# Sine products of three K blocks on GpSimd behind the cosines, with a new order of all steps

**Trace summary.** The page is one execution under the profiler, slowest core; times in us unless marked ns, Lnnn a source line. Parts: engine busy times, 40 slices in busy tenths (PEclk is TensorE's granted clock), DMA queues, the critical chain, the costliest instruction groups (busy, mean ns, idle before and its releaser), DMA issues.

```text
span 181.2 us, 3513 instructions; the slowest of 8 cores (177.4 to 181.2 us)
## 1 busy us (share of the span) xinstructions
PE 164.6 (91%) x1287; PEld 120.2 (66%) x1287; DVE 125.3 (69%) x254; ACT 95.2 (53%) x210; POOL 75.5 (42%) x78
## 2 busy tenths in 40 slices
PE   6654999999999999999899999989999999986692
PEld 2132888878867678767587667656677666875471
DVE  6389648987887555656598879876967854338853
ACT  2065655464443544326565747966979578532210
POOL 8553874735499402003645205182247022302420
PEclk9965589888899999999999999999999999999999
DMA  5999940655996179003866599998989620000003
GB/s 104 290 292 358 288 175 4 179 157 127 139 274 187 46 163 250 8 0 95 179 207 205 135 242 268 291 309 199 291 190 204 179 74 17 0 4 0 0 0 116
DMA packets 16944, 28.29 MB, mean 156 GB/s; under 512 B 1440, under 2 KB 8736, under 8 KB 16928
## 3 DMA queue, kind: packets, MB, share of 16 engines
q1 hardware_dynamic: 16928, 28.08, 58.4%
HBM read 18.90 MB, written 9.18 MB: 155 GB/s over the span
## 4 chain that ended last, share of the span: by engine, by line
PE 76%; DMA 9%; DVE 7%; ACT 2%; issue 2%; POOL 1%; SPq 1%; DVEq 0%; POOLq 0%
PE ps L991 33%; PE ps L1069 11%; PE ps L1043 11%; PE ps L1102 9%; DMA at_hl<-out_parts 6%; PE ps L1132 3%; DMA v_all<-x 3%; PE ps L1000 2%; PE ps L1077 2%; PE ps L1046 2%; DVE small L776 1%; DVE rec L863 1%; ACT v_all L645 1%; POOL small L566 1%; DVE xT L791 1%
## 5 line engine op out<-in xcount | busy, mean ns | idle before, releaser
L702 ACT ACTIVATE probs<-ps 128x384 f32<-128x384 f32 (+3 forms) x88 | 42.6, 524 | 29.0 <-PE ps L1077 16.8
L833 DVE TENSOR_REDUCE max_parts<-ps 128x1 f32<-128x512 f32 x64 | 35.8, 584 | 10.4 <-PE ps L1043 7.0
L991 PE MATMUL ps<-xT,w_hl 128*128 128x512 f32 (+1 forms) x144 | 35.7, 384 | 0.1
L1043 PE MATMUL ps<-k_high,q_diag 128*128 128x512 f32 (+2 forms) x96 | 34.7, 396 | 0.8 <-DVE max_parts L833 0.7
L1069 PE MATMUL ps<-query_stack,key_stack 128*128 128x512 f32 (+7 forms) x128 | 34.4, 355 | 0.5 <-ACT probs L702 0.5
L991 PEld LDWEIGHTS ps<-xT,w_hl 128*128 128x128 f32 x144 | 25.7, 204 | 3.8 <-issue 0.2
L991 PE MATMUL ps<-w_hl,xT 128*128 128x512 f32 x96 | 26.9, 411 | 0.0
L1069 PEld LDWEIGHTS ps<-query_stack,key_stack 128*128 128x128 f32 x128 | 22.3, 195 | 2.1 <-issue 0.9
L580 POOL TENSOR_TENSOR rot<-rot,tables 128x512 f32<-128x512 f32 (+1 forms) x9 | 12.8, 1426 | 24.1 <-DVE swapped L800 24.1
L831 DVE TENSOR_REDUCE neg_max<-ps 128x1 f32<-128x128 f32 (+3 forms) x32 | 14.9, 484 | 11.3 <-PE ps L1046 11.2
L1043 PEld LDWEIGHTS ps<-k_high,q_diag 128*128 128x128 f32 x96 | 18.3, 195 | 5.7 <-DVE max_parts L833 2.8
(11 more groups left out here) (102 smaller groups left out, 229.8 us busy)
## 6 DMA issues: line engine op xcount, KB each, us to landing
key_stack<-k_parts SPq DMA_DIRECT2D x8, 768.0 KB, 7.6
k_parts<-k_high SPq DMA_DIRECT2D x16, 256.0 KB, 4.6
v_all<-x SPq DMA_DIRECT2D x4, 512.0 KB, 8.0
k_parts<-low SPq DMA_DIRECT2D x8, 256.0 KB, 4.3
query_stack<-q_parts SPq DMA_DIRECT2D x16, 96.0 KB, 4.1
probs<-wv SPq DMA_DIRECT2D x1, 1024.0 KB, 12.3
q_parts<-q_high SPq DMA_DIRECT2D x8, 128.0 KB, 2.3
raw_end<-wo SPq DMA_DIRECT2D x1, 1024.0 KB, 7.4
```

The lines of the kernel that those rows point to most:

```text
L702: nc.scalar.activation(probs_of[b % 2][:, probs_at(u):probs_at(u) + cols], score_bank(g, u)[:, 0:cols], ACT.Exp, scale=SCALE).then_inc(exp ...
L833: nc.vector.tensor_reduce(max_parts[:, i - NB // 2, a:a + 1], src, AX.X, ALU.max).then_inc(max_read, 1)
L991: done = mm(out_ap, stationary(a), moving(b), start=first and p == 0, stop=last_of_group and p == 2)
L1043: last = mm(bank, q_diag[:, g % 2, i].rearrange("p h q -> p (h q)"), k_high[:, g // 2 % 2, a * CHUNK:a * CHUNK + n], start=True, stop=not ...
```

**Old kernel.**

- measured, median of 3: 184.94 us (184.8 to 186.32)
- the profiled execution's own time: 182.97 us
- its span, slowest core: 181.2 us
- PE busy: 164.6 us, 91%
- VectorE (DVE) busy: 125.3 us, 69%
- ScalarE (ACT) busy: 95.2 us, 53%
- GpSimd (POOL) busy: 75.5 us, 42%
- chain that ended last: PE 76%, DMA 9%, DVE 7%

**Reference program.**

```python
x = x + attn(layernorm(x))
x = x + ffn(layernorm(x))
# attn: q, k, v = x @ wq, x @ wk, x @ wv; rotary on q and k:
#   o0 = x0 * cos - x1 * sin;  o1 = x0 * sin + x1 * cos
#   out = softmax(causal(q @ k.T / 4)) @ v;  return out @ wo
# ffn: xf @ W_base.T + b_base + 2 * top-2-of-8 routed rank-16 products (A_stack, B_stack)
```

**Patch.** For the K items from the fourth rotary item on (blocks 1, 2 and 3, six halves) the product of `swapped` with the sines is issued by GpSimd, in program order with the cosines. The sines of Q and of K's block 0 stay on VectorE. PLAN is a new list; of its differences the parts named later:

```diff
-    stats 0; stats 1; rstd 0; norm_even 0; rstd 1; T 0; norm_odd 0; T 1; W K 0; T_high 0; norm_even 1; T_high 1; T_low 0; stats 2;
+    stats 0; stats 1; rstd 0; W K 0; norm_even 0; rstd 1; W_low K 0; T 0; norm_odd 0; T 1; T_high 0; T_high 1; norm_even 1;
...
-    reduce 4 2 0; reduce 4 3 0; reduce 4 4 0; reduce 4 4 1; low Q 3 0; keep 1; load 4; fetch 0; fetch 1; cosine K 3 0; exp 2 3;
+    S 2 4; sine K 3 0; reduce 4 2 0; reduce 4 3 0; reduce 4 4 0; reduce 4 4 1; low Q 3 0; load 4; keep 1; fetch 0; cosine K 3 0;
...
-    reduce 4 6 0; reduce 4 6 1; add K 3 0; swap K 3 1; cosine K 3 1; PV 2 1; sine K 3 1; reduce 4 7 0; PV 2 2; M 5 0 0; M 5 1 0;
+    reduce 4 5 0; reduce 4 5 1; reduce 4 6 0; add K 3 0; reduce 4 6 1; reduce 4 7 0; reduce 4 7 1; swap K 3 1; sine K 3 1;
+    cosine K 3 1; PV 2 1; PV 2 2; S 3 0; M 5 0 0; S 3 1; M 5 1 0; M 5 2 0; S 3 2; S 3 3; M 5 3 0; M 5 4 0; reduce 5 0 0;
+    reduce 5 1 0; reduce 5 2 0; reduce 5 3 0; add K 3 1; reduce 5 4 0; rows 4; PV 2 3; S 3 4; S 3 5; M 5 4 1; round 4;
...
-    reduce 5 3 0; reduce 5 4 0; PV 2 3; rows 4; M 5 4 1; S 3 4; S 3 5; reduce 5 4 1; round 4; gather 0; fetch 2; high K 3 0;
+    reduce 5 4 1; gather 0; fetch 1; fetch 2; exp 3 0; exp 3 1; exp 3 2; WT 0; exp 3 3; diagonal 6 1; O 2 0 2; exp 3 4; PV 3 0;
...
-    S 3 8; S 3 9; S 3 10; M 5 7 0; diagonal 6 1; exp 3 5; exp 3 6; diagonal 6 2; exp 3 7; reduce 5 5 0; reduce 5 5 1; invert 0 0;
-    reduce 5 6 0; reduce 5 6 1; reduce 5 7 0; M 5 7 1; S 4 0; S 4 1; reduce 5 7 1; high K 3 1; diagonal 6 3; WT 2; exp 3 8;
+    high K 3 1; exp 3 7; reduce 5 5 0; reduce 5 5 1; reduce 5 6 0; reduce 5 6 1; S 4 0; S 4 1; invert 0 0; reduce 5 7 0;
+    reduce 5 7 1; invert 0 1; divide 0 0 2; diagonal 6 2; WT 2; diagonal 6 3; exp 3 8; exp 3 9; diagonal 7 0; exp 3 10; exp 4 0;
...
+            def times_sine(kind, d, c):
+                r, n = turn_of[kind, d, c], width(kind)
+                other = swapped[:, 0:n]
+                pool.wait_ge(swap_done, r + 1)
+                nc.gpsimd.tensor_tensor(blocks(other, kind), blocks(other, kind), table(1, kind, c), ALU.mult).then_inc(sine_done, 1)
+
...
+                elif step[0] == "sine" and turn_of[step[1:]] >= COSINES_ON_DVE and step[1] == "K":
+                    times_sine(*step[1:])
...
-                elif step[0] == "sine":
+                elif step[0] == "sine" and not (turn_of[step[1:]] >= COSINES_ON_DVE and step[1] == "K"):
                     times_sine(*step[1:])
```

More of the change, by code:

```diff
@@ L113 @@
 PLAN = """
-    stats 0; stats 1; rstd 0; norm_even 0; rstd 1; T 0; norm_odd 0; T 1; W K 0; T_high 0; norm_even 1; T_high 1; T_low 0; stats 2;
-    T_low 1; norm_odd 1; T 2; W_low K 0; rstd 2; norm_odd 2; stats 3; norm_even 2; W Q 0; T_high 2; rstd 3; W_low Q 0; T_low 2;
-    T 3; T_high 3; T_low 3; T 4; norm_even 3; T_high 4; W V 0; T 5; K 0 0 0; K 0 0 1; T 6; K 0 0 2; K 0 0 3; W_low V 0; W V 1;
-    T_high 5; T_high 6; W V 2; W V 3; W_low V 1; T_low 4; norm_odd 3; T_low 5; W_low V 2; T 7; V 0 0; read K 0 0; T_high 7; V 0 1;
@@ L118 @@
[L118 to L145, removed]
@@ L146 @@
-    M 4 0 0; K 3 0 3; PV 1 2; low K 2 1; keep 0; cosine Q 3 0; add Q 3 0; reduce 3 7 1; rows 3; PV 1 3; M 4 1 0; K 3 1 0; S 2 0;
-    S 2 1; M 4 2 0; S 2 2; M 4 3 0; S 2 3; K 3 1 1; high Q 3 0; read K 3 0; O 1 0 2; exp 2 0; exp 2 1; diagonal 5 0; exp 2 2;
-    reduce 4 0 0; swap K 3 0; round 3; reduce 4 1 0; M 4 4 0; M 4 4 1; S 2 4; K 3 1 2; M 4 5 0; K 3 1 3; M 4 5 1; sine K 3 0;
-    reduce 4 2 0; reduce 4 3 0; reduce 4 4 0; reduce 4 4 1; low Q 3 0; keep 1; load 4; fetch 0; fetch 1; cosine K 3 0; exp 2 3;
@@ L150 @@
-    S 2 5; S 2 6; M 4 6 0; M 4 6 1; S 2 7; PV 2 0; M 4 7 0; S 2 8; M 4 7 1; S 2 9; S 2 10; diagonal 5 1; diagonal 5 2; exp 2 4;
-    exp 2 5; exp 2 6; read K 3 1; exp 2 7; exp 2 8; diagonal 5 3; exp 2 9; diagonal 6 0; exp 2 10; reduce 4 5 0; reduce 4 5 1;
-    reduce 4 6 0; reduce 4 6 1; add K 3 0; swap K 3 1; cosine K 3 1; PV 2 1; sine K 3 1; reduce 4 7 0; PV 2 2; M 5 0 0; M 5 1 0;
-    S 3 0; S 3 1; M 5 2 0; S 3 2; reduce 4 7 1; S 3 3; M 5 3 0; M 5 4 0; reduce 5 0 0; add K 3 1; reduce 5 1 0; reduce 5 2 0;
@@ L154 @@
-    reduce 5 3 0; reduce 5 4 0; PV 2 3; rows 4; M 5 4 1; S 3 4; S 3 5; reduce 5 4 1; round 4; gather 0; fetch 2; high K 3 0;
-    exp 3 0; exp 3 1; WT 0; WT 1; exp 3 2; exp 3 3; O 2 0 2; exp 3 4; S 3 6; M 5 5 0; M 5 5 1; S 3 7; PV 3 0; M 5 6 0; M 5 6 1;
-    S 3 8; S 3 9; S 3 10; M 5 7 0; diagonal 6 1; exp 3 5; exp 3 6; diagonal 6 2; exp 3 7; reduce 5 5 0; reduce 5 5 1; invert 0 0;
-    reduce 5 6 0; reduce 5 6 1; reduce 5 7 0; M 5 7 1; S 4 0; S 4 1; reduce 5 7 1; high K 3 1; diagonal 6 3; WT 2; exp 3 8;
@@ L158 @@
[L158 to L165, removed]
@@ L166 @@
-    WT_low 4; WT_low 5; S 5 4; S 5 5; M 7 4 0; M 7 4 1; reduce 7 4 0; reduce 7 4 1; PV 5 0; M 7 5 0; S 5 6; S 5 7; M 7 5 1; S 5 8;
-    M 7 6 0; S 5 9; M 7 6 1; S 5 10; WT 6; exp 5 4; exp 5 5; WT 7; exp 5 6; exp 5 7; exp 5 8; exp 5 9; reduce 7 5 0; reduce 7 5 1;
-    reduce 7 6 0; round 6; reduce 7 6 1; M 7 7 0; PV 5 1; PV 5 2; M 7 7 1; S 6 0; reduce 7 7 0; reduce 7 7 1; S 6 1; exp 5 10;
-    S 6 2; PV 5 3; rows 7; round 7; invert 1 0; invert 1 1; divide 1 0 2; S 6 3; S 6 4; exp 6 0; exp 6 1; exp 6 2; O 5 0 2;
@@ L170 @@
-    keep 5; gather 2; S 6 5; WO 0 0 2; S 6 6; S 6 7; invert 2 0; exp 6 3; exp 6 4; exp 6 5; exp 6 6; WT 8; exp 6 7;
-    att_high 1 0 2; WT_low 6; WT_low 7; att_low 1 0 2; S 7 0; S 7 1; PV 6 0; PV 6 1; S 7 2; S 7 3; S 7 4; WO 1 0 2; S 7 5;
-    invert 2 1; divide 2 0 2; exp 7 0; exp 7 1; O 6 0 1; exp 7 2; WT 9; exp 7 3; exp 7 4; S 7 6; S 7 7; exp 7 5; exp 7 6; exp 7 7;
-    att_high 2 0 2; WT_low 8; att_low 2 0 2; WT_low 9; PV 7 0; PV 7 1; S 6 8; S 6 9; S 6 10; O 7 0 1; exp 6 8; exp 6 9; exp 6 10;
@@ L174 @@
-    SEL 3 0 1; S 7 8; PV 6 2; PV 6 3; invert 3 0; divide 3 0 1; WO 2 0 2; S 7 9; S 7 10; exp 7 8; att_high 3 0 1; exp 7 9;
-    exp 7 10; O 6 1 2; att_low 3 0 1; WO 3 0 1; PV 7 2; x1 0; PV 7 3; stats3 0; rstd3 0; O 7 1 2; SEL 3 1 2; xn 0; XT 0;
-    invert 3 1; divide 3 1 2; XT_high 0; att_high 3 1 2; att_low 3 1 2; XT_low 0; WO 3 1 2; x1 1; route 0; top_two 0; stats3 1;
-    xn 1; weigh 0; mix 0; BASE 0 0; BASE 0 1; XT 1; BASE 0 2; BASE 0 3; HT 0; rstd3 1; XT_high 1; HT_high 0; XT_low 1; route 1;
@@ L178 @@
-    HT_low 0; top_two 1; weigh 1; mix 1; BASE 1 0; B 0; BASE 1 1; BASE 1 2; HT 1; BASE 1 3; HT_high 1; HT_low 1; y 0; B 1; y 1
+    stats 0; stats 1; rstd 0; W K 0; norm_even 0; rstd 1; W_low K 0; T 0; norm_odd 0; T 1; T_high 0; T_high 1; norm_even 1;
+    norm_odd 1; stats 2; T_low 0; T_low 1; T 2; rstd 2; norm_odd 2; stats 3; norm_even 2; T_high 2; W Q 0; rstd 3; W_low Q 0;
+    T_low 2; T 3; T_high 3; T_low 3; T 4; T_high 4; W V 0; norm_even 3; T 5; K 0 0 0; K 0 0 1; T 6; K 0 0 2; K 0 0 3; W_low V 0;
@@ new lines @@
+    W V 1; T_high 5; T_high 6; W V 2; W V 3; W_low V 1; T_low 4; norm_odd 3; T_low 5; W_low V 2; T 7; V 0 0; read K 0 0; T_high 7;
+    V 0 1; T_low 6; T_low 7; swap K 0 0; V 0 2; W_low V 3; Q 0 0 0; V 0 3; copy_V 0; W K 1; sine K 0 0; cosine K 0 0; W_low K 1;
+    Q 0 0 1; Q 0 0 2; Q 0 0 3; K 0 1 0; K 0 1 1; add K 0 0; read Q 0 0; high K 0 0; low K 0 0; swap Q 0 0; cosine Q 0 0;
+    sine Q 0 0; K 0 1 2; K 0 1 3; V 1 0; V 1 1; add Q 0 0; W Q 1; read K 0 1; high Q 0 0; swap K 0 1; sine K 0 1; cosine K 0 1;
@@ new lines @@
+    V 1 2; V 1 3; K 1 0 0; K 1 0 1; K 1 0 2; W_low Q 1; low Q 0 0; add K 0 1; masks; W K 2; diagonal 0 0; diagonal 0 1;
+    diagonal 0 2; diagonal 0 3; high K 0 1; copy_V 1; low K 0 1; K 1 0 3; M 0 0 0; M 0 1 0; K 1 1 0; Q 1 0 0; M 0 2 0; K 1 1 1;
+    M 0 3 0; K 1 1 2; read K 1 0; reduce 0 0 0; swap K 1 0; reduce 0 1 0; reduce 0 2 0; reduce 0 3 0; cosine K 1 0; sine K 1 0;
+    add K 1 0; K 1 1 3; Q 1 0 1; M 0 4 0; M 0 4 1; Q 1 0 2; V 2 0; M 0 5 0; Q 1 0 3; V 2 1; M 0 5 1; M 0 6 0; V 2 2; M 0 6 1;
@@ new lines @@
+    M 0 7 0; V 2 3; diagonal 1 0; read K 1 1; high K 1 0; W Q 2; diagonal 1 1; W K 3; read Q 1 0; diagonal 1 2; diagonal 1 3;
+    reduce 0 4 0; swap K 1 1; reduce 0 4 1; reduce 0 5 0; load 0; load 1; low K 1 0; reduce 0 5 1; reduce 0 6 0; cosine K 1 1;
+    sine K 1 1; reduce 0 6 1; add K 1 1; swap Q 1 0; V 3 0; M 0 7 1; V 3 1; cosine Q 1 0; reduce 0 7 0; reduce 0 7 1; sine Q 1 0;
+    add Q 1 0; V 3 2; M 1 0 0; V 3 3; copy_V 2; copy_V 3; high K 1 1; high Q 1 0; W Q 3; diagonal 2 0; M 1 1 0; rows 0; M 1 2 0;
@@ new lines @@
+    V 4 0; M 1 3 0; M 1 4 0; V 4 1; reduce 1 0 0; reduce 1 1 0; reduce 1 2 0; round 0; reduce 1 3 0; reduce 1 4 0; V 4 2; M 1 4 1;
+    V 4 3; M 1 5 0; V 5 0; M 1 5 1; V 5 1; M 1 6 0; M 1 6 1; V 5 2; S 0 0; M 1 7 0; S 0 1; ones 0; W_low K 2; W_low Q 2;
+    low K 1 1; W_low K 3; W_low Q 3; reduce 1 4 1; reduce 1 5 0; reduce 1 5 1; reduce 1 6 0; reduce 1 6 1; reduce 1 7 0; M 1 7 1;
+    V 5 3; copy_V 4; diagonal 2 1; diagonal 2 2; diagonal 2 3; exp 0 0; copy_V 5; exp 0 1; reduce 1 7 1; S 0 2; M 2 0 0; M 2 1 0;
@@ new lines @@
```

(47 more changed lines are left out.)

**Effect.** The kernel now needs 1.0% more time.

With the change the kernel took 186.13 us in the median of 20 runs, the kernel before 185.2 us. The ratio is 1.0101, with an interval of 1.0055 to 1.0146: slower by about 1.9 us. (Ratios leave disturbed runs out, so they are not the quotients of these medians.) The traces are of one execution each, and some cores, most of them of one die, have a granted clock of 0.81 for a while before 51 us; stages are therefore compared as medians over the eight cores, from about 60 us on, when every core has the full clock again. Later falls are few, and are told where they bear on the argument.

A forecast was written before the change was run, and what follows sets the result against it. TensorE was taken to set the pace, VectorE next to the limit. Gains of 0.7 and 0.5 us less 0.6 us at the start gave about 0.6 us off 184.9: 184.3 us, between 182.2 and 186.8.

The forecast's parts named there:

- the price of the new order: Whole kernel: gains of 0.7 and 0.5 us against 0.6 us at the start, about 0.6 us off 184.9.
- the cost at the start: Start: ScalarE casts K's first weight piece before normalising the first tile, which may cost 0.6 us.
- Six sines off VectorE: VectorE: six sine products leave, 6 x 0.69 = 4.1 us less, most of it becoming idle time.
- GpSimd's 7.7 us more: GpSimd: six sine products at 1.29 us; each K half's sum waits about 1.3 us longer, little reaching TensorE.
- 0.7 us from the stall near 118 us: Stall at 118 us: gather requested ahead of W_base's 1 MB fetch, reciprocals some maxima later; gain 0.7 us.
- 0.5 us from smaller waits: VectorE's maxima: their smaller waits shrink, counted as a gain of 0.5 us.
- The other side: K's sums: longer GpSimd products hold the swapped buffer, six 0.5 us stalls, 187.3 us; slower by over 1% had 0.18.

**Why the prediction was wrong.**

The change was forecast to gain 0.6 us, 184.3 us; measured were 186.13 us and a ratio of 1.0101 (1.0055 to 1.0146). The main cause is the order of steps around the last block of Q (block 3) and around the end, not the price of the products. First, the low part of Q's block 3 is made and stored later than before, because its high part stands behind two other copies on ScalarE and because, on GpSimd, it now stands behind a sine product that waits for its input. So the stacks of head group 4 are loaded closer ahead of the 1 MB fetch of wo, the output projection's weights; wo lands in 8.46 us where it took 7.32 us (medians of eight cores), ScalarE's cast of wo waits 0.95 to 1.51 us on six of eight cores, the copy of group 2's output is queued behind it, and TensorE stands 1.05 to 1.61 us. From 110 to 126 us this cost 17.50 - 16.25 = 1.25 us in the median core. Second, from 139 to 155 us the new order took 17.09 us where the old one took 15.86 us, on every core; 0.3 us of that came back in the last stage. With Q's block 3 made early and the end in its old order, and the six sines still on GpSimd, the kernel took 183.03 us against 184.12 us before, a ratio of 0.9963 (0.9923 to 1.0003).

The step that failed is the price of the new order. The sum gave it two gains, 0.7 and 0.5 us, and one cost, 0.6 us at the start; its other moves were put at nothing without a reason. Two of them cost 1.25 and 1.23 us, and the cost at the start was not there.

Point by point:

- *Six sines off VectorE are 4.1 us less there, mostly idle.* Right: VectorE's busy time fell by 4.3 us and its waits for TensorE's maxima grew from 20.7 to 24.9 us (slowest core).
- *GpSimd's 7.7 us more do not lie on the path, since each sum of K only waits 1.3 us longer and has maxima ahead of it.* This failed too, as far as it goes by the sums alone. The products took 1.29 us each as forecast, and the sums were indeed not the trouble. What was left out is what stands behind a sine in GpSimd's queue: the sine waits for VectorE's swap, and the low part of Q behind it feeds a load. With the code of the change alone, in the old order, GpSimd stood 3.05 us there (one core's trace) and the kernel took 1.0173 times as long as before (1.0083 to 1.0263); with the low part moved ahead of that one sine, 1.0041 (0.9995 to 1.0087), and from 110 to 126 us 15.87 us instead of 19.33 us. In the new order the sines' share is smaller: with them back on VectorE the stacks of group 4 were asked for 0.5 us earlier, of the 1.1 us that they had come later than before, and that stage took 16.80 us instead of 17.50 us. The ratio was 1.0054 (0.9983 to 1.0126), whose interval overlaps that of the change, and in the traces the whole was no shorter, as TensorE then stood for the stacks of group 5.
- *0.7 us from the stall near 118 us, where VectorE waits for the gather of finished outputs, and 0.5 us from smaller waits.* The gather did leave the chain, and from 60 to 110 us 0.46 us were won. In the trace before, the gather's stall had cost TensorE 0.66 us on the slowest core, 0.29 to 0.53 us on three others and nothing on four. But the place on the chain went to another transfer: the chain runs 8.36 us through wo's fetch, and TensorE's idle time from 100 to 120 us rose from 0.25 to 1.40 us (slowest core). The gain turned into a new wait that the prediction did not look for, though the same cast could be seen waiting 0.67 and 1.07 us on two cores before.
- *0.6 us lost at the start, by ScalarE's early cast of K's first weight piece.* Not seen. In the medians of eight cores the low part of the first transposed tile came 2.6 us later (14.29 against 11.67 us), but that of the third at 17.68 against 17.60 us, and the first product of V's second tile ended at 31.70 us against 32.58 us. The early cast seems to have used time in which the tiles waited anyway; no run tried it alone.
- *The other side, 187.3 us by longer GpSimd products and stalls at each sum.* The time came near that figure by chance, for another reason: the slowest cosine became shorter (1.31 us, from 2.95 us), and no such row of stalls shows.
- *The end* was not costed at all. The old order put back there brought 17.09 us down to 15.87 us on its own; 0.3 us of it went to the last stage, so 0.9 us were won. Which step it is was not tried one by one. The trace points to the copy of group 5's output, which now stands ahead of group 6's exponentials on ScalarE and waits for its products. ScalarE after, then before (core 3):

```profile
141.82 0.49 ACT L711 ACTIVATE probs<-ps 128x384 f32<-128x384 f32 x1 [1.16 <-PE ps L1111]
143.68 0.37 ACT L720 COPY out_raw<-ps 128x256 f32<-128x256 f32 x1 [1.37 <-PE ps L1111]
143.95 2.35 ACT L711 ACTIVATE probs<-ps 128x512 f32<-128x512 f32 x5
```

```profile
141.80 0.49 ACT L702 ACTIVATE probs<-ps 128x384 f32<-128x384 f32 x1 [1.47 <-PE ps L1102]
142.92 1.52 ACT L702 ACTIVATE probs<-ps 128x512 f32<-128x512 f32 x3 [0.63 <-PE ps L1077]
144.32 0.39 ACT L711 COPY out_raw<-ps 128x256 f32<-128x256 f32 x1
```

Before, the exponentials start after 0.63 us and the copy needs no wait; after, ScalarE idles 1.37 us first.
